# Four graph layers on one core: the attention scores computed a second time with keys on partitions, in place of transposing the probabilities

### What does this kernel compute?

```python
# layer 0, h = x
q, k, v = split_heads(h @ W.T + b)                 # for Wq, Wk, Wv
scores = einsum('bhqd,bhkd->bhqk', q, k) / sqrt(32)
scores = where(adj == 0, -inf, scores)
attn = softmax(scores, axis=-1)
out = einsum('bhqk,bhkd->bhqd', attn, v) @ Wo.T + bo
x = layernorm(x + out)
# then x = layernorm(x + L(x)) for the layers 1, 2 and 3
```

### Which lines change?

The transposes of `p` and the copies out of PSUM are gone. In their place, after the 16 units of a half (four heads) have their row maxima, DVE splits the negative maxima into two fp16 parts, PE transposes these to rows, ACT copies them, and DMAs write them as two more rows of the packed queries, against rows of constants in the packed keys. A second matmul for each unit, with keys as its stationary side, then yields scores with keys on partitions and the maximum already subtracted; ACT takes their exponential straight into `pT`. The mask goes in before the exponential by one more matmul (a bf16 identity times a block of 0 and -3e38) for key blocks 1 and 3, and after it by an int32 product with 0 or 1 on GpSimd for key blocks 0 and 2. The first scores and their exponential remain, for the maximum and the sum. The product with `v` now takes 512 queries at a time. Around it: `v` gets two buffers, the packed q and k three rotating ones, the scaling of `x` on GpSimd goes away (the constants of the first layer norm take its place), waits for setup are moved to where they are used, and the whole table WHEN is drawn up anew with 512 slots a step.

```diff
-SLOTS = 64
+SLOTS = 512
+ROW = 16384.0
+TOP = 6.0e4
+PE_MASKED = (1, 3)
+POOL_MASKED = (0, 2)
...
-    "scalar": {"exp_scores": [68 + u for u in UNIT], "evict_pt": [72 + u for u in UNIT], "xt_high": [20],
...
-    "tensor": {"scores": [64 + u for u in UNIT], "transpose_p": [72 + u for u in UNIT],
-               "times_v": [88, 100, 105, 106, 125, 126, 145, 145], "q": [24, 36], "k": [28, 44], "v": [81, 82],
...
+    "tensor": {"scores": [512, 528, 544, 560, 576, 592, 608, 624, 640, 656, 672, 688, 704, 721, 736, 752, 768, 784,
+               800, 816, 832, 848, 864, 880, 896, 912, 928, 944, 960, 976, 992, 1008], "turned_scores": [873, 889,
+               905, 921, 937, 953, 969, 985, 1001, 1017, 1034, 1049, 1065, 1081, 1097, 1113, 1129, 1145, 1161, 1177,
+               1193, 1209, 1225, 1242, 1257, 1273, 1289, 1305, 1321, 1337, 1353, 1369], "times_v": [965, 1029, 1093,
+               1157, 1221, 1285, 1349, 1413], "q": [241, 326], "k": [275, 346], "v": [686, 703], "m": [812, 1069],
...
+            def load_shift(b, c):
+
+                sp.wait_ge(row_ready, count(NC, b, c + 1))
+                sp.wait_ge(sT_done, turned_before(b, c))
+                for g in range(4):
+                    sp.dma_start(qkp[SUM:SUM + 2, 0, pack_slot(b, c), g, :],
+                                 row16[2 * g:2 * g + 2, c, :]).then_inc(row_loaded[c], 16)
...
-            def scale_xr(b):
-                loaded = early(pool, count(16, b + 1))
-                pool.wait_ge(setup_pool, 1)
-                pool.wait_ge(xr_loaded, loaded)
-                pool.tensor_scalar(xr[:], xr[:], XS, 1.0, ALU.mult, ALU.mult).then_inc(xr_scaled, 1)
...
+            def mask_exp(b, u):
+
+                k = turned_unit(u)[0]
+                pool.wait_ge(pT_exp, count(UNITS, b, u + 1))
+                pool.wait_ge(maskT_ready, len(POOL_MASKED))
+                pool.tensor_tensor(pT_bits[:, pT_slot(b, u), :], pT_bits[:, pT_slot(b, u), :],
+                                   maskT[:, POOL_MASKED.index(k), :], ALU.mult).then_inc(pT_ready, 1)
...
-            def exp_scores(b, u):
+            def sum_exp(b, u):
                 act.wait_ge(z_ready, count(UNITS, b, u + 1))
-                act.wait_ge(pt_done, count(UNITS, b, u - RING + 1))
...
-                act.activation(p[:, u % RING, :], z[:, u % RING, :], ACT.Exp, bias=nmax[:, u:u + 1], scale=-1.0,
+                act.activation(z[:, u % RING, :], z[:, u % RING, :], ACT.Exp, bias=nmax[:, u:u + 1], scale=-1.0,
                                accum_out=sum_p[:, sum_column(u):sum_column(u) + 1]).then_inc(p_ready, 1)
...
-            def evict_pt(b, u):
-                t, g, _, _ = unit(u)
-                grp = u // GROUP
-                act.wait_ge(pt_done, count(UNITS, b, u + 1))
-                if u % GROUP == 0:
-                    act.wait_ge(pv_done, count(4, b, grp - 1))
-                act.activation(pT[:, grp % 2, g, :, P * (t % 2):P * (t % 2) + P],
-                               pt_ps[u % 2][:].rearrange("p (k q) -> p k q", k=NT), ACT.Copy).then_inc(pt_ready, 1)
+            def exp_turned(b, u):
+                act.wait_ge(sT_done, count(UNITS, b, u + 1))
+                if u % 4 == 0:
+                    act.wait_ge(pv_done, max(0, (UNITS * b + u - TURNED) // 4 + 1))
...
+                act.activation(pT[:, pT_slot(b, u), :], sT_ps[u % 2][:], ACT.Exp, scale=SCORE).then_inc(pT_exp, 1)
...
+            def shift(b, c):
+
+                own = nmax[:, HALF * c:HALF * c + HALF].rearrange("p (g t) -> p t g", t=NT)
+                dve.wait_ge(z_ready, count(UNITS, b, HALF * (c + 1)))
+                dve.tensor_scalar(shift_f[:], own, 1.0 / (SCORE * ROW), TOP, ALU.mult, ALU.min).then_inc(shift_step, 1)
+                dve.wait_ge(shift_step, count(4, b, 2 * c + 1))
+                dve.wait_ge(row_done, count(NC, b - 1, c + 1))
+                dve.tensor_scalar(shift16[:, c, :, :, 0], shift_f[:], -TOP, None, ALU.max).then_inc(shift_step, 1)
+                dve.wait_ge(shift_step, count(4, b, 2 * c + 2))
+                dve.tensor_tensor(shift16[:, c, :, :, 1], shift_f[:], shift16[:, c, :, :, 0],
+                                  ALU.subtract).then_inc(shift_ready, 1)
...
-            def transpose_p(b, u):
-                pe.wait_ge(p_ready, count(UNITS, b, u + 1))
-                pe.wait_ge(pt_ready, count(UNITS, b, u - 1))
-                for k in range(NT):
-                    mm = pe.transpose(pt_ps[u % 2][:, P * k:P * k + P], p[:, u % RING, P * k:P * k + P], ident[:])
-                mm.then_inc(pt_done, 1)
...
+            def shift_T(b, c):
+
+                pe.wait_ge(shift_ready, count(NC, b, c + 1))
+                pe.wait_ge(ident16_ready, 1)
+                pe.wait_ge(*bank_free("m", c, b))
+                bank = side_bank("m", c)
+                for t in range(NT):
+                    mm = pe.matmul(bank[0:8, P * t:P * t + P], shift16[:, c, t].rearrange("p g w -> p (g w)"), ident16[:],
+                                   start=True, stop=True)
+                mm.then_inc(row_done, 1)
+
+            def turned_scores(b, u):
+                k, g, c = turned_unit(u)
...
+                pe.wait_ge(pT_exp, count(UNITS, b, u - 1))
+                if k in PE_MASKED:
+                    pe.matmul(sT_ps[u % 2][:], ident_b[:], farT[:, PE_MASKED.index(k), :], start=True, stop=False)
+                pe.matmul(sT_ps[u % 2][:], qkp[:, 1, pack_slot(b, c), g, P * k:P * k + P],
+                          qkp[:, 0, pack_slot(b, c), g, :], start=(k in POOL_MASKED), stop=True).then_inc(sT_done, 1)
+
+            def times_v(b, part):
+
+                c, k = divmod(part, NT)
+                if k in POOL_MASKED:
+                    pe.wait_ge(pT_ready, masked(b, 4 * part + 3))
+                else:
+                    pe.wait_ge(pT_exp, count(UNITS, b, 4 * part + 4))
...
+                for g in range(4):
+                    h = 4 * c + g
+                    mm = pe.matmul(o_ps[DH * g:DH * g + DH, :], v[:, b % 2, k, DH * h:DH * h + DH],
+                                   pT[:, pT_slot(b, 4 * part + g), :], start=(k == 0), stop=(k == NT - 1))
+                mm.then_inc(pv_done, 1)
```

More of the change, by code:

```diff
@@ L36 @@
 FAR = -3.0e38
+ROW = 16384.0
+TOP = 6.0e4
+PE_MASKED = (1, 3)
+POOL_MASKED = (0, 2)
 LAYERS = (0, 1, 2, 3)
-UNIT = range(0, SLOTS, 2)
-SETUP_SLOTS = [2, 8, 16, 22, 28, 34, 40, 46, 52]
+UNIT = range(0, SLOTS, 16)
+POOL_UNITS = [u for u in range(SLOTS // 16) if u % 16 // 4 in POOL_MASKED]
+SETUP_SLOTS = [16, 64, 128, 176, 224, 272, 320, 368, 416]
 WHEN = {
[L44 to L47, removed]
-    "scalar": {"exp_scores": [68 + u for u in UNIT], "evict_pt": [72 + u for u in UNIT], "xt_high": [20],
[L49 to L53, removed]
[3 rows of a table removed]
[L57 to L60, removed]
-    "tensor": {"scores": [64 + u for u in UNIT], "transpose_p": [72 + u for u in UNIT],
[5 rows of a table removed]
@@ new lines @@
+    "sync": {"load_xt": [18], "pack": [245, 548], "load_shift": [630, 1035], "load_xr": [1103], "store": [2420]},
+    "gpsimd": {"mask_exp": [895, 911, 927, 943, 1023, 1039, 1055, 1071, 1151, 1167, 1183, 1199, 1279, 1295, 1311,
+               1327], "split_xt": [219], "scale_xt": [86], "split_qk": [315, 346, 576, 723], "shift_xr": [1348],
+               "split_x1": [1596], "add_bias1": [1631], "split_x3": [2031], "add_bias3": [2093], "rsqrt": [1565,
+               1733, 1981, 2113]},
+    "scalar": {"sum_exp": [564, 580, 595, 611, 627, 643, 659, 675, 691, 707, 723, 739, 755, 771, 787, 803, 819, 835,
+               851, 867, 883, 899, 915, 931, 947, 963, 979, 995, 1011, 1027, 1043, 1059], "exp_turned": [884, 900,
+               916, 932, 948, 964, 980, 996, 1012, 1028, 1044, 1060, 1077, 1093, 1108, 1124, 1140, 1156, 1172, 1188,
+               1204, 1220, 1236, 1252, 1268, 1284, 1300, 1316, 1332, 1348, 1364, 1380], "xt_high": [201], "qk_high":
+               [300, 328, 528, 654], "shift_row": [833, 1070], "v_evict": [712, 729], "r_evict": [997, 1354],
[3 rows of a table added]
@@ new lines @@
+    "vector": {"row_max": [512, 529, 544, 560, 576, 592, 608, 624, 640, 656, 672, 688, 704, 720, 736, 752, 768, 784,
+               800, 816, 832, 848, 864, 880, 896, 912, 928, 944, 960, 976, 992, 1008], "shift": [758, 1027],
+               "evict_qk": [241, 287, 339, 362], "sum_inverse": [901, 1106], "normalise": [1162, 1428], "o_low":
[3 rows of a table added]
+               "logit_max": [1818], "logits": [1829, 1836, 1843, 1900], "wh_low": [1857, 1911], "eT_low": [1879,
+               1915, 1939, 1950], "add_yo": [1953, 1954], "mean_var2": [1955], "apply2": [1989, 1990], "xT_low3":
+               [2019, 2063], "ax_low3": [2064, 2074], "add_mi3": [2089, 2092], "add_mj3": [2095, 2098], "mean_var3":
+               [2111], "apply3": [2117, 2134]},
@@ L86, in build @@
     UNITS = H * NT
-    GROUP = 8
-    LAST = 3
-    assert (NT, NC, DH, 2 * UNITS) == (4, 2, 32, SLOTS)
+    HALF = UNITS // NC
```

(162 more changed lines are left out.)

56 lines of the change are left out of this document (33 added, 23 removed), and 17 rows, old and new, of the table WHEN.

### What does the profiler show before the change?

How to read it: one execution, slowest core, us unless ns; L and a number is a source line. 1 busy time by engine, 2 the same in 40 slices (tenths; PEclk the granted TensorE clock), 3 DMA queues, 4 the chain that set the end, 5 groups by cost and what they waited for, 6 DMA issues and landing times. The chain is left out here.

```text
span 1314.3 us, 30237 instructions
## 1 busy us (share of the span) xinstructions
PE 1210.6 (92%) x10208; PEld 875.2 (67%) x10208; DVE 1121.6 (85%) x2914; ACT 955.0 (73%) x2132; POOL 403.3 (31%) x327
## 2 busy tenths in 40 slices
PE   3878999999999999999999999999999999999765
PEld 1545767777676776767677676767677676766543
DVE  2867989989888998989898898989899898989764
ACT  3878867868686887868688786968868696877221
POOL 2214043241514324151422415142342515122302
PEclk9989999999999999999999999999999999999877
DMA  7212112002121200212121011212111121100000
GB/s 219 51 56 57 26 42 55 20 26 57 41 58 41 57 22 22 57 41 58 41 58 29 29 43 41 58 41 57 41 30 30 41 58 41 41 17 18 1 17 16
DMA packets 56759, 57.66 MB, mean 44 GB/s; under 512 B 7328, under 2 KB 51488, under 8 KB 56608
## 3 DMA queue, kind: packets, MB, share of 16 engines
q1 hardware_dynamic: 56608, 55.74, 15.7%
HBM read 22.15 MB, written 8.39 MB: 23 GB/s over the span
## 5 line engine op out<-in xcount | busy, mean ns | idle before, releaser
L473 ACT ACTIVATE pT<-pt_ps 128x512 f32<-128x512 f32 x512 | 304.8, 596 | 115.5 <-PE pt_ps L928 110.5
L464 ACT ACTIVATE p<-z,nmax 128x512 f32<-128x512 f32 x512 | 369.1, 721 | 8.6 <-DVE nmax L667 7.9
L667 DVE CUSTOM_DVE_ANT_0 z<-s_ps,mask 128x512 f32<-128x512 f32 x512 | 342.0, 682 | 13.3 <-issue 9.3
L928 PE MATMUL pt_ps<-ident,p 128*128 128x128 f32 x2048 | 311.2, 274 | 1.8 <-ACT pT L473 1.7
L928 PEld LDWEIGHTS pt_ps<-ident,p 128*128 128x128 f32 x2048 | 257.0, 142 | 53.3 <-issue 5.5
L921 PE MATMUL s_ps<-qkp 96*128 96x512 f16 x512 | 197.5, 386 | 28.4 <-DVE nmax L667 26.5
L943 PE MATMUL o_ps<-pT,v 128*32 128x256 f32 x2048 | 134.6, 386 | 2.8 <-ACT pT L473 2.8
L422 POOL TENSOR_SCALAR ve<-mv 128x4 f32<-128x4 f32 x64 | 12.4, 193 | 337.4 <-DVE mv L717 337.4
L722 DVE TENSOR_SCALAR res<-res,mv,rstd 128x256 f32<-128x256 f32 x256 | 102.1, 461 | 14.1 <-POOL rstd L426 14.1
L401 POOL TENSOR_TENSOR qk<-qk 128x512 f16<-128x512 f32 x64 | 75.0, 1172 | 106.1 <-ACT qk L486 106.1
L383 POOL TENSOR_TENSOR xt_l<-xt,xt_h 128x1024 f16<-128x1024 f32 x16 | 34.3, 2143 | 234.3 <-ACT xt_h L479 234.3
(11 more groups left out here) (123 smaller groups left out, 2596.1 us busy)
## 6 DMA issues: line engine op xcount, KB each, us to landing
qkp<-qk SPq DMA_DIRECT2D x384, 64.0 KB, 2.1
xt<-xT SPq DMA_DIRECT2D x16, 512.0 KB, 5.3
xr<-x SPq DMA_DIRECT2D x16, 512.0 KB, 4.1
out<-res SPq DMA_DIRECT2D x16, 512.0 KB, 3.2
zm<-adj SPq DMA_DIRECT2D x1, 1024.0 KB, 8.7
eT<-adjT SPq DMA_DIRECT2D x1, 1024.0 KB, 10.7
pT<-wq SPq DMA_DIRECT2D x1, 256.0 KB, 2.9
pT<-wk SPq DMA_DIRECT2D x1, 256.0 KB, 3.2
```

The lines of the kernel that those rows point to most:

```text
L464: act.activation(p[:, u % RING, :], z[:, u % RING, :], ACT.Exp, bias=nmax[:, u:u + 1], scale=-1.0, accum_out=sum_p[:, sum_column(u):sum_co ...
L473: act.activation(pT[:, grp % 2, g, :, P * (t % 2):P * (t % 2) + P], pt_ps[u % 2][:].rearrange("p (k q) -> p k q", k=NT), ACT.Copy).then_in ...
L667: dve.tensor_tensor_reduce(z[:, u % RING, :], s_ps[u % 2][:], mask[:, t, :], -SCORE, -FAR, ALU.add, ALU.min, nmax[:, u:u + 1]).then_inc(z_ ...
L928: mm = pe.transpose(pt_ps[u % 2][:, P * k:P * k + P], p[:, u % RING, P * k:P * k + P], ident[:])
```

### How long did it take before?

| what | value |
|---|---|
| median of 3 runs | 1317.48 us (1316.32 to 1320.59) |
| the profiled execution: its own time / its span | 1316.09 / 1314.3 us |
| PE busy | 1210.6 us, 92% of the span |
| DVE busy | 1121.6 us, 85% |
| ACT busy | 955.0 us, 73% |
| POOL busy | 403.3 us, 31% |
| mean granted PE clock | 0.98 of full speed |

### Did it help?

New time over old: 1.095, so slower.

The changed kernel takes 1443.32 us (median of 4, 1438.8 to 1447.83) against 1317.6 us: a ratio of 1.095, 95% interval 1.091 to 1.099. It is 126 us slower; the forecast was 33 us faster.

What follows compares the result with a forecast made beforehand. PE was taken to bound the steady part, with DVE right beside it after the change; 16 batches at about 73.2 us save 45 us, a longer end costs about 12, net about 33 less: 1284 us, range 1255 to 1322.

Steps and rivals of the forecast that it cites:

- PE falls to 70.6 us a batch: PE, steady part: transposes removed (14.1 us), matmuls added (7.0, 3.5 and some 0.5 us), so about 3.1 us less a batch.
- DVE gains 1.2 us and stands at 69.4: DVE, each batch: six small operations at 0.16 us with waits, on top of 68.2 us; a second limit beside PE.
- 16 products at 1.17 us make 43 of 73 us on GpSimd: GpSimd, each batch: mask products priced like the fp32 subtraction, added to 25.0 us busy; claimed to be no limit.
- the gaps stay, so that a batch takes about 73.2 us: Steady part: PE's gaps of about 2.3 us a batch remain with two engines near full; 16 batches save 45 us.
- ACT trades a copy for an exponential of the same cost: ACT, each unit: a copy of 596 ns gives way to an exponential of the same tile, no change.
- some 20 units stand alone at the end, for about 12 us: End of the kernel: the last batch's turned units wait for row maxima, at ACT's 0.6 us each, lengthening the end.
- The strongest way to the other side: Integer product costs double or blocks DVE, which passes 74 us; batch stays 76 us, end longer: 1330 us; slower 0.22.
- The gain itself: Whole kernel: 45 us saved over 16 batches against about 12 us more at the end, net about 33 us less.

### Why was the prediction wrong?

**The main cause.** GpSimd holds up those operations of DVE that work on SBUF tensors alone, and DVE then holds up PE: a batch takes 85.3 us in place of 76.1, and DVE's busy time in it rises from 68.5 to 77.6 us. This is shown by kernels in which GpSimd's operations are cut from 512 or 1024 columns to 4: the older ones (scaling and splitting x, splitting q and k and the layers' inputs, adding biases), the new mask products, or both. The 125.7 us are the sum of three steps. With GpSimd's long operations cut in both kernels, the change makes the kernel 58.6 us faster (1280.1 to 1221.6 us). The older GpSimd operations cost 149.5 us in the changed kernel against 37.5 in the old one, 112.0 us more. The 16 products a batch add 72.3 us (1371.1 to 1443.3 us). So the larger part of what is lost comes from operations that the change did not touch, only moved.

How much of the 112 us is due to the new slots, no run separates. The older operations lengthen DVE's busy time by 2.7 us a batch in the old kernel (65.8 to 68.5) and by 7.5 in the new one (66.2 to 73.7), but the batch by 1.5 and by 10.0 us. That fits DVE's slack, which is larger in the old kernel without them (65.8 of 74.6 us busy) than in the new one (66.2 of 70.4), but it was not tested.

That it is the hold-up, and not waiting for GpSimd's results, shows in the waits of the kernel after between 250 and 1150 us (total us, times, longest). PE's are all for DVE:

```profile
PE s_ps L997 <- DVE nmax L728: 36.0, 32, 2.1
PE side_ps L1103 <- DVE res L795: 32.4, 10, 3.2
PE side_ps L1043 <- DVE ax L805: 13.6, 11, 1.3
PE side_ps L1043 <- DVE wh L866: 13.5, 11, 1.2
PE side_ps L1043 <- DVE o_l L768: 2.4, 11, 0.2
```

PE and ACT wait for no result of GpSimd there. DVE's only wait for one has 6.6 us, and 6.5 us with GpSimd's long operations cut:

```profile
DVE res L795 <- POOL rstd L473: 6.6, 10, 0.7
```

Point by point:

- That PE falls to 70.6 us a batch was right: 70.1 us with GpSimd's long operations cut and the clock full. In the kernel as it is, PE is busy for 76.0 us, with stretches at half clock (granted 0.50, in 10.2 us of every batch) that come after its gaps behind DVE.
- That DVE gains 1.2 us and stands at 69.4 was near in the gain (three operations of 0.16 to 0.18 us, twice a batch, 1.0 us) and wrong in the sum: DVE is busy for 77.6 us a batch. The 9.1 us more of DVE match the 9.2 us more of the batch. The term that was missing is the stretch, the time by which DVE's operations exceed their own short times: 10.1 us a batch against 2.8, and the 2.8 were already part of the 68.2 us that the forecast started from.
- That 16 products at 1.17 us make 43 of 73 us on GpSimd, "no limit", is the step that failed: it priced GpSimd's work, new and old, at nothing for DVE. Size and load were nearly right (1.28 us, 45.0 us a batch). But load was the wrong question: GpSimd's time is time in which certain DVE operations are held up, and DVE had been forecast at 69.4 of 73 us, with hardly any slack to give. Added to the old kernel, where no engine waits for their results, the products still cost 59 us.
- That the gaps stay, so that a batch takes about 73.2 us, was wrong for the same reason: the prediction took over 2.3 us of gaps in PE from the kernel before although the whole table of slots was new. They became 9.3 us (85.3 less 76.0), and 0.3 us with GpSimd's long operations cut. The sum itself, 70.6 and 2.3, gives 72.9.
- That ACT trades a copy for an exponential of the same cost was right (588 ns against 596).
- That some 20 units stand alone at the end, for about 12 us, was right in the count (22 exponentials begin after the last row maximum, before 3). Its size is in part luck: with GpSimd's long operations cut in both kernels, the time less 16 batches is 95.7 us against 86.7, 9 us more, but those exponentials end 41.3 us behind the last row maximum in place of 5.1, between work of other layers. In the kernels as they are the time less 16 batches falls, from 100.0 to 78.6 us.
- The strongest way to the other side, that the product blocks DVE's operations and the time is 1330 us, named the mechanism, but priced it from the products alone and stopped DVE at 74 us, where 77.6 were measured; and its 1330 us lay outside the range that was stated, up to 1322.
- The gain itself is there once GpSimd holds nothing up: 58.6 us with its long operations cut in both kernels, where 33 were forecast.

The rule behind it is in the Trainium skill, page "SBUF — State Buffer", section "Who interferes with whom": DVE and GpSimd share a pair of SBUF ports. DVE contends for it with copies and tensor-scalar operations in a two-port mode, and with operations that have two SBUF inputs against a GpSimd operation that reads SBUF; whoever issues first has the pair for the whole instruction, and the other blocks. The trace agrees: the layer norm's last step (fp32, SBUF to SBUF) takes up to 2.45 us in place of 0.4, while the row maximum with one operand in PSUM stays between 653 and 693 ns, though 139 of its 512 began inside a long GpSimd operation. It goes the other way too: a bias addition on GpSimd that began 0.58 us before the end of a held operation of DVE took 2.81 us, in the kernel before 2.37. In which mode DVE ran its operations, no trace shows.

What stays open: how much of the loss the half clock adds was not measured by itself. An estimate of the most that it can be is 5.9 us a batch, PE's busy time of 76.0 us less the 70.1 with GpSimd's long operations cut; the products added to the old kernel cost their 59 us with the clock full. That the older operations would cost less at other slots of the new kernel was not tried either.

### What carries over to other kernels?

Before moving elementwise work to an idle GpSimd, list DVE's operations that copy or scale from SBUF to SBUF or read two SBUF tensors: here each was held for the rest of a GpSimd operation where the two met, so GpSimd's load counts against DVE's slack. A table of slots that keeps the two apart is worth protecting: in the kernel with the redrawn table untouched operations were 112 us dearer. In the trace the hold-up shows as longer busy time of DVE, not as idle time, so compare the mean of the same operation in both traces, beside its shortest. Where an operation is held every time, as the copy of the inverse sums was (1047 ns at the least between 250 and 1150 us, 427 ns with GpSimd's long operations cut), the shortest hides it too.

### What did the runs show of the hardware?

The int32 product of 128x512 on GpSimd took 1.28 us, hardly more than the fp32 subtraction of the same size (1.17 us in the kernel before, 1.24 in the changed one). The stretch of DVE's operations that overlap a product most was a poor guide to the product's cost: 1.8 us a batch, or 2.6 against the times with GpSimd cut, where the products cost 4.5 (72.3 us over 16). What makes up the rest was not traced. DVE's batch-norm statistics, which read fp32 from SBUF too, kept their 418 ns in both kernels (407 to 431), although 146 of the 256 in the changed one began inside a GpSimd operation of over 1.04 us. An operation of DVE that was held ended at a distance behind the GpSimd operation that hardly varies (0.146 to 0.154 us for the layer norm's last step, 0.546 to 0.550 for the product in the logits), whenever it had begun.
